# Unit 0's operands in smaller pieces: x^T in four loads, G in two column halves, high and low parts on three engines

## The chip, the core and the metric

The kernel runs on one core of a Trainium2 chip. The metric is the device time of one execution in microseconds, and of several executions the median. Engines are TensorE (PE), VectorE (DVE), ScalarE (ACT), GpSimd (POOL) and the queue that issues the loads (SP).

## What is computed

Eight graphs of 1024 nodes with 256 features pass through one attention-like layer with a norm in place of the softmax, then a residual and a layer norm:

```python
q = jnp.einsum('bnd,ed->bne', neuron_states, Wq)
k = jnp.einsum('bnd,ed->bne', neuron_states, Wk)
v = jnp.einsum('bnd,ed->bne', neuron_states, Wv)
rel = jnp.einsum('bnd,bmd->bnm', q, k)
rel = adjacency.T[None, :, :] * rel
rel = rel / jnp.linalg.norm(rel, axis=2, keepdims=True)
return jnp.einsum('bnm,bmd->bnd', rel, v)
# and around it: x = _layernorm(x + _L0_gnn_ref(x, adj, ...), axis=-1)
```

All data is fp32.

## The kernel before

The two projections q and k are folded into one 256x256 matrix G = Wq^T Wk, so that the scores are x G x^T. For each half graph (a unit, sixteen in all) the kernel computes y = G^T x^T for the unit's 512 columns (two tiles e=0,1 of 128x512), eight score tiles of 128x512 from y and x^T, the mask by adj, the sum over the nodes (zt) and a last product with Wv.

Every matmul operand but the weights of G is held as a high and a low part in the fast 32-bit matmul type: high is a cast, low is value minus high. A product is three matmuls: high by high, high by low, low by high. Casts are done by ScalarE (`to_hi`, line 509), subtractions by VectorE (`to_lo`, line 789), or by POOL for x^T and x of later units (lines 718, 726).

All engines run a program written out by hand, with semaphores between them. SP issues: the two halves of the weights Wq, Wk (`wqk`, line 249), x^T of unit pair 0 in two loads of 512 KB, one for each unit (`load_xt`, line 233: `raw0` has unit 0's columns for both halves d of the features, `raw1` unit 1's), then it waits for the first of these and issues adj and x (from line 254).

TensorE's head: six warm-up matmuls on zeros (`keep_warm(WARM[0])`, line 310; into a ring bank that nothing reads), G by four matmuls of 256 columns, plain fp32, in one PSUM bank (line 315; the trace has two passes for each, and so for each of the warm-up's), four more warm-up matmuls (line 318), then y of units 0 and 1 (`project_y`, line 325, four tiles of six matmuls), then unit 0's scores and sums. Each of ring's four PSUM banks is freed when its low part is made.

ScalarE's head casts the first x^T piece, then all of G, then three more pieces (`split_xt0`, line 511 on), then `fold`, a small constant, and y. VectorE's head makes low parts in the order piece 0, G, pieces 1 to 3 (line 793). A piece i is 128x512: feature half i % 2 of unit i // 2. POOL builds constants and then has nothing until x of unit 0 is cast.

`MT` is 8, `NT` 4, `KT` 2, `P` 128, `D` 256, `HALF` 512.

Of the kernel before, what the change touches and what calls it, by code (L numbers as in the profile page):

```python
# [5 lines left out]
F32 = mybir.dt.float32  # L6
F32R = mybir.dt.float32r
U32 = mybir.dt.uint32
ALU = mybir.AluOpType
# [14 lines left out]
COLS = HALF // QUAD  # L24
WARM = (6, 4)
ADDS = MT - 1
# [57 lines left out]
def build(nc, x, xT, adj, wqk, wvT, out):  # L84
    ctx = ExitStack()
    with ctx:  # L86
# [46 lines left out]
        fin = [bank(f"fin{i}") for i in range(2)]  # L133
        g_bank = fin[0]

        wqk_in = [sem(f"wqk_in{e}") for e in range(KT)]
        wv_in = sem("wv_in")
        adj_in = [sem(f"adj_in{m}") for m in range(MT)]
        raw_in = [sem(f"raw_in{i}") for i in range(2)]
        x_in = [sem(f"x_in{h}") for h in range(2)]  # L140
        stored = [sem(f"stored{h}") for h in range(2)]
# [12 lines left out]
        xt_hi_done = sem("xt_hi_done")  # L154
        xt0_lo_done = sem("xt0_lo_done")
        xt_lo_done = sem("xt_lo_done")
# [74 lines left out]
        def _(sp):  # L231
# [18 lines left out]
            for c in range(2):  # L250
                load_xt(c, 0)

# [11 lines left out]
            def next_xt(u, c):  # L264

                if at(u, 0):
                    sp.wait_ge(xt0_lo_done, 2 * c + 2)
                    load_xt(c, 2 * P)
                elif not at(u, UNITS - 2):
                    sp.wait_ge(xn_lo_done, u * 2 + (2 * c + 2))  # L270
                    load_xt(c, u * P + 2 * P)
# [28 lines left out]
        def _(pe):  # L300
# [4 lines left out]
            def keep_warm(count):  # L305
                for _ in range(count):
                    mm(ring[RING - 1][:, 0:P], sq[0][:, 0:P], sq[0][:, 0:P], True, True)

            pe.wait_ge(zeros_done, 1)
            keep_warm(WARM[0])  # L310
            for e in range(KT):
                pe.wait_ge(wqk_in[e], 16)
                for dt in range(KT):

                    last = mm(g_bank[:, dt * D:(dt + 1) * D], wqk_sb[:, e, 0, dt * P:(dt + 1) * P],
                              wqk_sb[:, e, 1, :], e == 0 and dt == 0, e == KT - 1, True)
            last.then_inc(g_done, 1)
            keep_warm(WARM[1])

            def wait_bank(order):  # L320

                if not before(order, RING):
                    pe.wait_ge(lo_done, order + (1 - RING))

            def project_y(w, kw, e):
                c = kw % 2
                xh, xl = xt_hi[kw // 2], xt_lo[kw // 2]
                if e == 0 and not before(w, 2):
                    pe.wait_ge(xt_hi_done, w * 2 + 2)
                    pe.wait_ge(xt_lo_done, w * 2 - 2)  # L330
                wait_bank(y_order(w, e))
                n_ = slice(c * HALF, (c + 1) * HALF)
                e_ = slice(e * P, (e + 1) * P)
                o = ring[y_bank(w, kw, e)][:, :]
                for d in range(KT):

                    first = before(w, 2) and e == 0
                    if first:
                        if at(w, 0) and d == 0:
                            pe.wait_ge(g_hi_done, 1)  # L340
                        pe.wait_ge(xt_hi_done, 2 * w + d + 1)
                    mm(o, g_hi[:, d, e_], xh[:, d, n_], d == 0, False)
                    if first:
                        pe.wait_ge(xt0_lo_done, 2 * w + d + 1)
                    mm(o, g_hi[:, d, e_], xl[:, d, n_], False, False)
                    if first and at(w, 0) and d == 0:
                        pe.wait_ge(g_lo_done, 1)
                    last = mm(o, g_lo[:, d, e_], xh[:, d, n_], False, d == KT - 1)
                last.then_inc(tile_full, 1)
# [150 lines left out]

            for w in range(2):
                for e in range(KT):
                    project_y(w, w, e)
            run_units(pe, first, unit, last)

        @block.scalar
        def _(act):
            def to_hi(dst, src):
                return nc.scalar.activation(dst, src, ACT.Copy)  # L509

            def split_xt0(i):
                if i % KT == 0:
                    act.wait_ge(raw_in[i // KT], 16)
                to_hi(xt_piece(xt_hi[0], i), raw_xt(i)).then_inc(xt_hi_done, 1)

            split_xt0(0)
            act.wait_ge(g_done, 1)
            to_hi(g_hi[:, :, :].rearrange("p k d -> p (k d)"), g_bank[:, :]).then_inc(g_hi_done, 1)
            for i in range(1, 4):
                split_xt0(i)  # L520
            act.wait_ge(fold_steps, 2 * QB)
# [153 lines left out]
        def _(pool):  # L675
# [90 lines left out]
            def last(u, k):  # L766
# [13 lines left out]
                inverse_deviation(u, k, 2, 4, u + 2)  # L780

            for i in range(2):
                split_xn(0, 0, i)
# [3 lines left out]
        def _(dve):  # L787
# [4 lines left out]
            nc.vector.memset(own_sum[:, :], 0.0).then_inc(zeros_done, 1)  # L792
            for i in range(4):
                if i == 1:
                    dve.wait_ge(g_hi_done, 1)
                    to_lo(g_lo[:, :, :].rearrange("p k d -> p (k d)"), g_bank[:, :],
                          g_hi[:, :, :].rearrange("p k d -> p (k d)")).then_inc(g_lo_done, 1)
                dve.wait_ge(xt_hi_done, i + 1)
                to_lo(xt_piece(xt_lo[0], i), raw_xt(i), xt_piece(xt_hi[0], i)).then_inc(xt0_lo_done, 1)

# [262 lines left out]
```

## Time and profile before

| what | us |
|---|---|
| median of 3 runs | 459.61 |
| the runs | 458.38, 459.61, 459.73 |
| the profiled execution | 458.43 |
| its span (first to last instruction) | 456.7 |
| PE busy in the span | 448.6 (98%) |
| DVE, ACT, POOL busy | 290.7, 238.0, 255.8 |

Times in the rows are us from the span's start. A row of the timeline begins with its start and the time it covers, then engine, line, operation and operands (result, then inputs), shapes and how many instructions the row merges; in brackets the idle time of the engine before it and what ended it. A matmul's recorded time reaches past the start of the next, as matmuls are pipelined; the distance of starts is the pace. PEld is the load of a matmul's stationary operand.

### The profile page before, as it was taken

How to read it: one execution, taken by the hardware profiler on the slowest of the kernel's cores; microseconds unless marked ns; L12 is line 12 of the kernel's file. 1: busy time of each engine (PE TensorE's matmuls, PEld its weight loads, DVE VectorE, ACT ScalarE, POOL GpSimd, SP SyncE). 2: the span in 40 equal slices, each digit the busy share in tenths (PEclk: the TensorE clock that was granted, in tenths of full speed). 3: DMA queues.
4: the chain of work that ended last, by engine and by line, in shares of the span. 5: the costliest groups of instructions: out<-in, count | busy, mean ns of one | idle time of the engine just before them, and what ended most of it. 6: DMA issues, size and time to landing. Idle time of an engine off the chain costs nothing.

```text
span 456.7 us, 7332 instructions
## 1 busy us (share of the span) xinstructions
PE 448.6 (98%) x2204; PEld 380.4 (83%) x2204; DVE 290.7 (64%) x634; ACT 238.0 (52%) x452; POOL 255.8 (56%) x222
## 2 busy tenths in 40 slices
PE   8999999999999999999999999999999999999994
PEld 7888888888888888888888888888888888888994
DVE  3656656666566666657666676566656676565874
ACT  4755365464554655555365454654556454554643
POOL 2593556735566555655637565574646735564542
PEclk9999999999999999999999999999999999999998
DMA  6910102304032031411213121131302313020022
GB/s 246 413 69 32 47 1 98 131 5 138 0 140 94 30 108 34 150 46 46 92 46 138 46 92 46 48 136 46 115 23 92 96 42 138 2 84 10 20 74 93
DMA packets 10963, 37.72 MB, mean 83 GB/s; under 512 B 1216, under 2 KB 1728, under 8 KB 10944
## 3 DMA queue, kind: packets, MB, share of 16 engines
q1 hardware_dynamic: 10800, 37.36, 23.4%
q8 instruction: 9, 0.15, 0.1%
q10 hardware_dynamic: 144, 0.13, 0.1%
q14 instruction: 10, 0.08, 0.1%
HBM read 29.10 MB, written 8.39 MB: 82 GB/s over the span
## 4 chain that ended last, share of the span: by engine, by line
PE 96%; DMA 1%; DVE 1%; issue 0%; ACT 0%; SPq 0%; POOLq 0%; POOL 0%
PE ring L303 48%; PE zt L303 39%; PE fin L303 9%; DMA raw<-xT 1%; SPq L249 0%; POOLq L86 0%; POOL rstd L703 0%; DVE xt_lo L789 0%; ACT xt_hi L509 0%; DVE g_lo L789 0%; ACT xo L662 0%; DVE xo L866 0%; DVE stats L876 0%; DVE meanvar L882 0%; DVE var_eps L886 0%
## 5 line engine op out<-in xcount | busy, mean ns | idle before, releaser
L711 POOL TENSOR_TENSOR sqsum<-sqsum,sq 128x512 f32<-128x512 f32 x112 | 145.4, 1298 | 146.2 <-ACT sq L566 145.9
L509 ACT ACTIVATE rel_hi<-ring 128x512 fp32r<-128x512 f32 x128 | 76.6, 599 | 200.5 <-DVE ring L806 200.2
L789 DVE TENSOR_TENSOR rel_lo<-ring,rel_hi 128x512 fp32r<-128x512 f32 x128 | 88.4, 691 | 105.7 <-ACT sq L566 101.8
L303 PE MATMUL zt<-rel_hi,xn_hi 128*128 128x512 f32 (+1 forms) x272 | 103.9, 382 | 0.0
L303 PE MATMUL zt<-rel_hi,xn_lo 128*128 128x512 f32 (+1 forms) x272 | 102.6, 377 | 0.0
L303 PE MATMUL zt<-rel_lo,xn_hi 128*128 128x512 f32 (+1 forms) x272 | 102.6, 377 | 0.0
L806 DVE TENSOR_TENSOR ring<-ring,adj_sb 128x512 f32<-128x512 f32 x128 | 88.2, 689 | 20.2 <-PE ring L303 19.4
L303 PE MATMUL ring<-y_hi,xt_hi 128*128 128x512 f32 x256 | 100.0, 391 | 0.0
L303 PE MATMUL ring<-y_lo,xt_hi 128*128 128x512 f32 x256 | 100.0, 390 | 0.0
L303 PE MATMUL ring<-y_hi,xt_lo 128*128 128x512 f32 x256 | 99.6, 389 | 0.0
L566 ACT ACTIVATE sq<-ring 128x512 f32<-128x512 f32 x112 | 66.6, 595 | 0.0
L303 PEld LDWEIGHTS zt<-rel_hi,xn_hi 128*128 128x128 f32 x272 | 51.2, 188 | 9.8
L303 PEld LDWEIGHTS zt<-rel_hi,xn_lo 128*128 128x128 f32 x272 | 51.2, 188 | 9.4
L303 PEld LDWEIGHTS zt<-rel_lo,xn_hi 128*128 128x128 f32 x272 | 51.2, 188 | 9.0
L303 PEld LDWEIGHTS ring<-y_hi,xt_lo 128*128 128x128 f32 x256 | 48.1, 188 | 10.2
L303 PEld LDWEIGHTS ring<-y_hi,xt_hi 128*128 128x128 f32 x256 | 48.2, 188 | 9.1
L303 PEld LDWEIGHTS ring<-y_lo,xt_hi 128*128 128x128 f32 x256 | 48.2, 188 | 8.9
L303 PE MATMUL fin<-wv_hl,zt_hi 128*128 128x256 f32 x240 | 44.1, 281 | 0.0
L303 PEld LDWEIGHTS fin<-wv_hl,zt_hi 128*128 128x128 f32 x240 | 39.1, 190 | 2.4
L866 DVE SCALAR_TENSOR_TENSOR xo<-fin,rnorm,xo 128x256 f32<-128x256 f32 x60 | 26.9, 470 | 18.8 <-POOL rnorm L698 12.1
L726 POOL TENSOR_TENSOR xn_lo<-raw,xn_hi 128x512 fp32r<-128x512 f32 x28 | 36.3, 1295 | 0.0
L718 POOL TENSOR_TENSOR xt_lo<-raw,xt_hi 128x512 fp32r<-128x512 f32 x28 | 36.2, 1294 | 0.0
(64 smaller groups left out, 482.6 us busy)
## 6 DMA issues: line engine op xcount, KB each, us to landing
raw<-xT SPq DMA_DIRECT2D x16, 512.0 KB, 3.4
xo<-x SPq DMA_DIRECT2D x16, 512.0 KB, 3.4
out<-xo SPq DMA_DIRECT2D x15, 512.0 KB, 2.6
raw<-x SPq DMA_DIRECT2D x14, 512.0 KB, 3.3
adj_sb<-adj SPq DMA_DIRECT2D x8, 512.0 KB, 7.7
wqk_sb<-wqk SPq DMA_DIRECT2D x2, 256.0 KB, 2.8
out<-xo SPq DMA_DIRECT2D x3, 128.0 KB, 1.9
wv_raw<-wvT SPq DMA_DIRECT2D x1, 256.0 KB, 7.4
```

The source lines that it names most:

```text
L303: return nc.tensor.matmul(o, l, r, start=start, stop=stop, skip_group_check=shared)
L509: return nc.scalar.activation(dst, src, ACT.Copy)
L566: nc.scalar.activation(dst[:, :], ring[s_bank(u, k, j)][:, :], ACT.Square).then_inc(squared, 1)
L711: nc.gpsimd.tensor_tensor(sqsum[h][:, :], sqsum[h][:, :], sq[(ADDS * h + j - 1) % 2][:, :], ALU.add).then_inc(added, 1)
L718: nc.gpsimd.tensor_tensor(xt_piece(xt_lo[nb], i), raw_xt(i), xt_piece(xt_hi[nb], i).bitcast(F32), ALU.subtract).then_inc(xt_lo_done, 1)
L726: nc.gpsimd.tensor_tensor(xn_piece(xn_lo, i), raw_xn(u, i), xn_piece(xn_hi, i).bitcast(F32), ALU.subtract).then_inc(xn_lo_done, 1)
L789: return nc.vector.tensor_tensor(dst, src, hi.bitcast(F32), ALU.subtract)
L806: nc.vector.tensor_tensor(t, t, adj_sb[:, j, (k % 2) * HALF:(k % 2 + 1) * HALF], ALU.mult).then_inc(masked, 1)
L866: nc.vector.scalar_tensor_tensor(t, fin_of(w, n), rnorm[h][:, n:n + 1], t, ALU.mult, ALU.add).then_inc(x_added, 1)
```

## The change

In words:

- Loads: each of the two x^T loads becomes two of 256 KB, one for each piece. The even pieces have semaphores of their own (`xt0_in`), the odd ones keep `raw_in`.
- G: the right operand is cut in two column halves c of 128, and each half goes to a PSUM bank of its own (`fin0`, `fin1`); for each e the halves follow each other, and `g_done` counts each half.
- Warm-up: four matmuls ahead of G, none behind.
- Casts: VectorE copies x^T piece 0 to its high part; ScalarE casts G's halves, then pieces 1 to 3, the first of them after VectorE's copy.
- Low parts: VectorE takes G's first half, piece 0, G's second half, piece 2; POOL takes pieces 1 and 3. Each has its own semaphore (`xt0_lo_done`), and SP's next x^T loads wait on these.
- y of unit 0 (`first_y`): the two tiles' twelve matmuls are interleaved in the order in which the operands are made. In `project_y`, now for unit 1 on, the product with g_lo stands ahead of that with xt_lo.

```diff
-WARM = (6, 4)
+WARM = 4
...
             for c in range(2):
-                load_xt(c, 0)
+                for d in range(KT):
+                    sp.dma_start(raw_xt(2 * c + d), xT_rows[c * P:(c + 1) * P, d * HALF:(d + 1) * HALF]
+                                 ).then_inc(raw_in[c] if d else xt0_in[c], 16)
...
-                    sp.wait_ge(xt0_lo_done, 2 * c + 2)
+                    sp.wait_ge(xt0_lo_done[2 * c], 1)
+                    sp.wait_ge(xt0_lo_done[2 * c + 1], 1)
...
-            keep_warm(WARM[0])
+            keep_warm(WARM)
             for e in range(KT):
                 pe.wait_ge(wqk_in[e], 16)
-                for dt in range(KT):
-
-                    last = mm(g_bank[:, dt * D:(dt + 1) * D], wqk_sb[:, e, 0, dt * P:(dt + 1) * P],
-                              wqk_sb[:, e, 1, :], e == 0 and dt == 0, e == KT - 1, True)
-            last.then_inc(g_done, 1)
-            keep_warm(WARM[1])
+                for c in range(2):
+                    for dt in range(KT):
+
+                        last = mm(g_bank(c)[:, dt, :], wqk_sb[:, e, 0, dt * P:(dt + 1) * P],
+                                  wqk_sb[:, e, 1, c * P:(c + 1) * P], e == 0 and dt == 0, e == KT - 1, True)
+                    if e == KT - 1:
+                        last.then_inc(g_done, 1)
...
+            def first_y():
+
+                def part(e, d, g, xx, start=False, stop=False):
+                    return mm(ring[y_bank(0, 0, e)][:, :], g[:, d, e * P:(e + 1) * P], xx[:, d, 0:HALF], start, stop)
...
-            for w in range(2):
-                for e in range(KT):
-                    project_y(w, w, e)
+            first_y()
+            for e in range(KT):
+                project_y(1, 1, e)
...
-            split_xt0(0)
-            act.wait_ge(g_done, 1)
-            to_hi(g_hi[:, :, :].rearrange("p k d -> p (k d)"), g_bank[:, :]).then_inc(g_hi_done, 1)
-            for i in range(1, 4):
-                split_xt0(i)
+            for c in range(2):
+                act.wait_ge(g_done, c + 1)
+                to_hi(g_half(g_hi, c), g_bank(c)).then_inc(g_hi_done, 1)
+
+            for i in range(1, 2 * KT):
+                if i == 1:
+                    act.wait_ge(xt_hi_done, 1)
+                act.wait_ge(raw_in[i // KT] if i % KT else xt0_in[i // KT], 16)
                 to_hi(xt_piece(xt_hi[0], i), raw_xt(i)).then_inc(xt_hi_done, 1)
...
+            for i in (1, 3):
+                pool.wait_ge(xt_hi_done, i + 1)
+                nc.gpsimd.tensor_tensor(xt_piece(xt_lo[0], i), raw_xt(i), xt_piece(xt_hi[0], i).bitcast(F32),
+                                        ALU.subtract).then_inc(xt0_lo_done[i], 1)
...
+            dve.wait_ge(xt0_in[0], 16)
+            nc.vector.tensor_copy(xt_piece(xt_hi[0], 0), raw_xt(0)).then_inc(xt_hi_done, 1)
+            g_split(0)
+            xt0_split(0)
+            g_split(1)
+            xt0_split(2)
```

TensorE, from the weights of G to y of unit 0, before. `fin` holds G, `ring0` and `ring1` the y tiles e=0 and e=1, and the brackets name the semaphores waited for:

```order
L303 MATMUL fin0<-wqk_sb 128x256 [waits wqk_in1]
L303 MATMUL fin0<-wqk_sb 128x256
L303 MATMUL ring3<-sq0 128x128 x4
L303 MATMUL ring0<-xt_hi0,g_hi 128x512 [waits xt_hi_done,g_hi_done]
L303 MATMUL ring0<-xt_lo0,g_hi 128x512 [waits xt0_lo_done]
L303 MATMUL ring0<-xt_hi0,g_lo 128x512 [waits g_lo_done]
L303 MATMUL ring0<-xt_hi0,g_hi 128x512 [waits xt_hi_done]
L303 MATMUL ring0<-xt_lo0,g_hi 128x512 [waits xt0_lo_done]
L303 MATMUL ring0<-xt_hi0,g_lo 128x512
```

The same place after:

```order
L312 MATMUL fin0<-wqk_sb 128x128 [waits wqk_in1]
L312 MATMUL fin0<-wqk_sb 128x128
L312 MATMUL fin1<-wqk_sb 128x128 x2
L312 MATMUL ring0<-xt_hi0,g_hi 128x512 [waits xt_hi_done,g_hi_done]
L312 MATMUL ring0<-xt_hi0,g_lo 128x512 [waits g_lo_done]
L312 MATMUL ring1<-xt_hi0,g_hi 128x512 [waits g_hi_done]
L312 MATMUL ring0<-xt_hi0,g_hi 128x512 [waits xt_hi_done]
L312 MATMUL ring0<-xt_hi0,g_lo 128x512
L312 MATMUL ring1<-xt_hi0,g_hi 128x512
L312 MATMUL ring0<-xt_lo0,g_hi 128x512 [waits xt0_lo_done0]
L312 MATMUL ring1<-xt_lo0,g_hi 128x512
```

The warm-up behind G is gone, and the products with xt_lo moved from the second and fifth place to the seventh and later.

ScalarE at the head, before:

```order
L509 ACTIVATE xt_hi0<-raw0 128x512 [waits raw_in0]
L509 ACTIVATE g_hi<-fin0 128x512 [waits g_done]
L509 ACTIVATE xt_hi0<-raw0 128x512
L509 ACTIVATE xt_hi0<-raw1 128x512 [waits raw_in1]
L509 ACTIVATE xt_hi0<-raw1 128x512
```

And after:

```order
L542 ACTIVATE g_hi<-fin0 128x2x128 [waits g_done]
L542 ACTIVATE g_hi<-fin1 128x2x128 [waits g_done]
L542 ACTIVATE xt_hi0<-raw0 128x512 [waits raw_in0,xt_hi_done]
L542 ACTIVATE xt_hi0<-raw1 128x512 [waits xt0_in1]
L542 ACTIVATE xt_hi0<-raw1 128x512 [waits raw_in1]
```

G, in two operations, moved ahead of the first x^T piece that ScalarE casts, and piece 0 left this engine.

## Rows read from the trace of the kernel before

**Rows 1.** The page's shares of the chain, and the chain's pieces at the head.
```profile
PE 96%; DMA 1%; DVE 1%; issue 0%; ACT 0%; SPq 0%; POOLq 0%; POOL 0%
...
1.71 5.18 DMA raw<-xT
```

**Rows 2.** TensorE's busy time by stretch: stretch, length, busy, instructions, clock, DMA share, GB/s.
```profile
9.60:446.00 436.40, 436.40 (x2141) 1.00 0.23 79
```

**Rows 3.** Timeline of TensorE and its weight loads, 8.0 to 11.5.
```profile
8.08 0.50 PE L303 MATMUL ring<-xt_hi,g_hi 128*128 128x512 f32 x1 [0.46 <-ACT g_hi L509]
...
8.92 0.19 PEld L303 LDWEIGHTS ring<-xt_hi,g_lo 128*128 128x128 f32 x1 [0.41 <-DVE g_lo L789]
...
9.52 0.19 PEld L303 LDWEIGHTS ring<-xt_lo,g_hi 128*128 128x128 f32 x1 [0.30 <-DVE xt_lo L789]
...
10.09 0.40 PE L303 MATMUL ring<-xt_hi,g_hi 128*128 128x512 f32 x1
...
11.24 0.39 PE L303 MATMUL ring<-xt_hi,g_lo 128*128 128x512 f32 x1
```

**Rows 4.** Timeline of ScalarE, 6 to 10.
```profile
6.91 0.63 ACT L509 ACTIVATE xt_hi<-raw 128x512 fp32r<-128x512 f32 x1 [4.83 <-DMA raw<-xT]
7.45 0.58 ACT L509 ACTIVATE g_hi<-fin 128x512 fp32r<-128x512 f32 x1
7.92 1.66 ACT L509 ACTIVATE xt_hi<-raw 128x512 fp32r<-128x512 f32 x3
9.48 0.30 ACT L509 ACTIVATE fold<-sqsum 128x128 fp32r<-128x128 f32 x1
```

**Rows 5.** Timeline of TensorE, warm-up and G, windows between 1 and 7.5.
```profile
1.12 2.93 PE L303 MATMUL ring<-sq 128*128 128x128 f32 x12 [1.12 <-DVE own_sum L792]
...
4.27 1.06 PE L303 MATMUL fin<-wqk_sb 128*128 128x256 f32 x2
...
6.13 0.59 PE L303 MATMUL fin<-wqk_sb 128*128 128x256 f32 x2
...
6.35 1.08 PEld L303 LDWEIGHTS ring<-sq 128*128 128x128 f32 x8
```

**Rows 6.** Timeline of VectorE, 7 to 9.
```profile
7.57 0.69 DVE L789 TENSOR_TENSOR xt_lo<-raw,xt_hi 128x512 fp32r<-128x512 f32 x1 [6.47 <-ACT xt_hi L509]
8.18 0.68 DVE L789 TENSOR_TENSOR g_lo<-fin,g_hi 128x512 fp32r<-128x512 f32 x1
```

**Rows 7.** Issues on SP's timeline, then single issues with us from issue to landing.
```profile
0.80 0.86 SPq L249 DMA_DIRECT2D wqk_sb<-wqk  x2
1.71 0.90 SPq L233 DMA_DIRECT2D raw<-xT  x2
...
9.38 0.56 SPq L246 DMA_DIRECT2D adj_sb<-adj  x1
...
wqk_sb<-wqk SPq DMA_DIRECT2D x1, 256.0 KB, 2.7
...
wqk_sb<-wqk SPq DMA_DIRECT2D x1, 256.0 KB, 2.9
...
raw<-xT SPq DMA_DIRECT2D x1, 512.0 KB, 5.2
...
raw<-xT SPq DMA_DIRECT2D x1, 512.0 KB, 5.9
...
adj_sb<-adj SPq DMA_DIRECT2D x1, 512.0 KB, 7.3
```

**Rows 8.** Busy times by stretch, all engines; the 1.00 behind POOL is the granted clock.
```profile
4.00:5.00 1.00, 1.00 (x4) 0.82 (x3) 0.00 (x0) 0.00 (x0) 0.66 (x3) 1.00 0.87 279
6.00:7.00 1.00, 1.00 (x8) 0.92 (x7) 0.00 (x0) 0.09 (x1) 0.00 (x0) 1.00 0.97 397
```

**Rows 9.** Timeline of POOL at 15.65, and VectorE's smallest subtraction at 38.1.
```profile
15.65 2.53 POOL L726 TENSOR_TENSOR xn_lo<-xo,xn_hi 128x512 fp32r<-128x512 f32 x2 [10.93 <-ACT xn_hi L509]
...
38.12 0.17 DVE L789 TENSOR_TENSOR colsum_hl<-colsum,colsum_hl 128x16 fp32r<-128x16 f32 x1
```

**Rows 10.** Timeline of VectorE, 19.8 to 20.1: the mask of unit 0's fourth score tile.
```profile
19.90 0.70 DVE L806 TENSOR_TENSOR ring<-ring,adj_sb 128x512 f32<-128x512 f32 x1
```

More of the change, by code:

```diff
@@ L133, in build, with g_half, g_bank @@
         fin = [bank(f"fin{i}") for i in range(2)]
-        g_bank = fin[0]
+        def g_half(t, c):
+            return t[:, :, c * P:(c + 1) * P]
+        def g_bank(c):
+            return fin[c][:, 0:D].rearrange("p (k d) -> p k d", k=KT)
         wqk_in = [sem(f"wqk_in{e}") for e in range(KT)]
@@ L139, in build @@
         raw_in = [sem(f"raw_in{i}") for i in range(2)]
+        xt0_in = [sem(f"xt0_in{i}") for i in range(2)]
         x_in = [sem(f"x_in{h}") for h in range(2)]
@@ L154, in build @@
         xt_hi_done = sem("xt_hi_done")
-        xt0_lo_done = sem("xt0_lo_done")
+        xt0_lo_done = [sem(f"xt0_lo_done{i}") for i in range(2 * KT)]
         xt_lo_done = sem("xt_lo_done")
@@ L323, in wait_bank @@
                     pe.wait_ge(lo_done, order + (1 - RING))
+            def first_y():
+                def part(e, d, g, xx, start=False, stop=False):
+                    return mm(ring[y_bank(0, 0, e)][:, :], g[:, d, e * P:(e + 1) * P], xx[:, d, 0:HALF], start, stop)
+                xh, xl = xt_hi[0], xt_lo[0]
+                pe.wait_ge(g_hi_done, 1)
+                pe.wait_ge(xt_hi_done, 1)
+                part(0, 0, g_hi, xh, start=True)
+                pe.wait_ge(g_lo_done, 1)
+                part(0, 0, g_lo, xh)
+                pe.wait_ge(g_hi_done, 2)
+                part(1, 0, g_hi, xh, start=True)
+                pe.wait_ge(xt_hi_done, 2)
+                part(0, 1, g_hi, xh)
+                part(0, 1, g_lo, xh)
+                part(1, 1, g_hi, xh)
+                pe.wait_ge(xt0_lo_done[0], 1)
+                part(0, 0, g_hi, xl)
+                part(1, 0, g_hi, xl)
+                pe.wait_ge(g_lo_done, 2)
+                part(1, 0, g_lo, xh)
+                part(1, 1, g_lo, xh)
+                pe.wait_ge(xt0_lo_done[1], 1)
+                part(0, 1, g_hi, xl, stop=True).then_inc(tile_full, 1)
+                part(1, 1, g_hi, xl, stop=True).then_inc(tile_full, 1)
             def project_y(w, kw, e):
@@ L335, in project_y @@
                 for d in range(KT):
-                    first = before(w, 2) and e == 0
+                    first = at(w, 1) and e == 0
                     if first:
-                        if at(w, 0) and d == 0:
-                            pe.wait_ge(g_hi_done, 1)
-                        pe.wait_ge(xt_hi_done, 2 * w + d + 1)
+                        pe.wait_ge(xt_hi_done, KT + d + 1)
                     mm(o, g_hi[:, d, e_], xh[:, d, n_], d == 0, False)
+                    mm(o, g_lo[:, d, e_], xh[:, d, n_], False, False)
                     if first:
[L344 to L348, printed above, removed]
+                        pe.wait_ge(xt0_lo_done[KT + d], 1)
+                    last = mm(o, g_hi[:, d, e_], xl[:, d, n_], False, d == KT - 1)
                 last.then_inc(tile_full, 1)
@@ L792, in _, with g_split, xt0_split @@
             nc.vector.memset(own_sum[:, :], 0.0).then_inc(zeros_done, 1)
[L793 to L797, printed above, removed]
-                dve.wait_ge(xt_hi_done, i + 1)
-                to_lo(xt_piece(xt_lo[0], i), raw_xt(i), xt_piece(xt_hi[0], i)).then_inc(xt0_lo_done, 1)
+            def g_split(c):
+                dve.wait_ge(g_hi_done, c + 1)
+                to_lo(g_half(g_lo, c), g_bank(c), g_half(g_hi, c)).then_inc(g_lo_done, 1)
+            def xt0_split(i):
+                dve.wait_ge(xt_hi_done, i + 1)
+                to_lo(xt_piece(xt_lo[0], i), raw_xt(i), xt_piece(xt_hi[0], i)).then_inc(xt0_lo_done[i], 1)
+            dve.wait_ge(xt0_in[0], 16)
[4 more added lines that the diff above has]
+            xt0_split(2)
             def mask(u, k, j):
```

3 lines of the change are left out of this document (removed).

## The prediction

> **What bounds the kernel now.** I read the chain of work that ended last first: 96% of the span is TensorE, and at the head the chain is issue of the weight loads, the load of x^T from 1.71 to 6.89, a ScalarE cast, two VectorE subtractions, and then only TensorE [rows 1]. The busy time by stretch says how complete that is: from 9.60 to 446.00 TensorE is busy for all 436.40 us [rows 2]. So nothing after 9.6 us can be won unless the matmuls start sooner, and whatever they start sooner is won whole, if no other engine and no load becomes late. The one place to look at is what TensorE does before 9.6.
>
> The y matmuls of unit 0 are that place. The first starts at 8.08, after a wait for g_hi; the third waits 0.41 more for g_lo and the fifth 0.30 for xt_lo of the second piece [rows 3]. From 10.09 to 11.24 five matmuls pass, 0.23 each, with no wait. The twelfth starts at 11.24 [rows 3]. Eleven steps of 0.23 from 8.08 would have put it at 10.6, so 0.65 us are stalls, and the rest is the late start.
>
> Why 8.08? ScalarE waits for raw (the first x^T load) until 6.91, casts one piece, then g_hi at 7.45 for 0.58, then three more pieces [rows 4]. G itself was there at about 6.7: the last of its passes starts at 6.34 (the row at 6.13 holds two, 0.21 apart, and ends at 6.72) [rows 5]. G stood for 0.7 us in ScalarE's queue behind a piece that came late. VectorE then made xt_lo before g_lo, at 7.57 and 8.18 [rows 6].
>
> **The change part by part.** I put unit 0's head on a clock of its own and compare the start of the twelfth y matmul, since after it both kernels have twelve y matmuls of unit 1 and then the same stream.
>
> Loads. Both weight halves are issued as now, and x^T follows from 1.71 as four loads in place of two. SP took 0.45 for each issue, so the last ends at about 3.5, well ahead of the wait for raw at 6.9 that holds adj back [rows 7]. No adj load is pushed. Before, weights landed at 0.80+2.7=3.5 and, by the row of 2.9, at 4.1; raw landed at 1.71+5.2=6.9 and its second half at 2.16+5.9=8.1 [rows 7]. No row shows a quarter of x^T. The first cannot land before 4.1, where the weights ahead of it do, and hardly after 6.9, where twice its bytes now do; I take the middle, 5.5, since it is half the bytes between the two. The second quarter stays at 6.9, the third lies between 6.9 and 8.1 (7.5), the fourth at 8.1. The weight loads have the very shape of the quarters (128 rows of 2 KB, 256 KB) and landed 0.6 apart, so small pieces do not look slow.
>
> The Trainium skill, "DMA: Bandwidth & Descriptors", section Bandwidth, speaks against the change: it asks for batches of 1 MiB or more. The rows just named do not bear that out for pieces queued behind each other; what it would cost if it held is the last rival.
>
> Warm-up and G. Six warm-up matmuls (twelve passes, 0.21 apart from 1.12 on [rows 5]) become four, which end at 2.8, and TensorE rests until the weights land at 3.5. Before, G's first pass started at 3.84 behind the warm-up's last, now it can at 3.5. A G pass of 256 columns took 0.43 at 4.27 and 0.21 at 6.13, though the granted clock reads 1.00 in both stretches [rows 5, 8]: the passes say 1.2 and 2.4 GHz, with the rise at about 5.8. A 128-column pass costs 0.21 at the lower level and 0.13 at the upper (eight at 6.35 in 1.08) [rows 5]. G is now sixteen 128-column passes. Eight for e=0 run from 3.5 to 5.2, the four of e=1 and the first half start at 5.2, 5.4, 5.6 and 5.8, and the last has 0.38 to its end, as now: the first half of G is done at 6.2. The second half's four start 0.13 apart, the last at 6.34: done at 6.7. The four warm-up matmuls behind G go; they cost nothing before, as TensorE waited 0.46 after them [rows 3].
>
> Casts. g_hi of one half is 128x256. Its bounds are 0.30, the 128x128 fold, and 0.58, the whole [rows 4]; by columns I take 0.39. So g_hi's first half runs 6.25 to 6.64, the second 6.75 to 7.14. The first x^T piece is now copied by VectorE, between 0.17 (16 columns) and 0.69 (a 512-column subtraction) [rows 6, 9]; from 5.5 it ends by 6.2 at the latest and hides behind G. If its load came at 6.9 it would not; that is a rival. ScalarE casts the second piece behind g_hi, starting 0.1 ahead of the cast before it as its rows do: 7.03 to 7.65. It also waits for VectorE's copy; behind it stand two pieces, fold and y_hi, which have time.
>
> The stream. Matmul 1 needs g_hi's first half and the copy: 6.69. Matmul 2 needs g_lo's first half, a 128x256 subtraction between 0.17 and 0.69, by columns 0.41: 6.66 to 7.07, so 7.13. Matmul 3 at 7.36 (g_hi's second half is there at 7.14). Matmul 4 needs the second piece: 7.70. Then 0.23 each: 7.93, 8.15, and 8.38 for the first with xt_lo, which VectorE has at 7.7. Matmul 9, at 8.84, wants g_lo's second half, done about 8.05. Matmul 11, at 9.29, wants xt_lo of the second piece, now on POOL: 7.68 plus the 1.27 of a POOL subtraction is 8.95, and POOL had nothing to do until 15.65 [rows 9]. Slack 0.3; a POOL operation 0.4 longer would cost 0.1. Matmul 12 starts at 9.52. Unit 1's y needs the third piece at 9.75 (cast by 8.2), the fourth at 10.43 (cast by 8.75), its xt_lo from POOL at 10.9 (8.97+1.27=10.25). No wait.
>
> **The sum.** 11.24 - 9.52 = 1.72 us: 1.39 from the earlier first matmul and 0.33 of the 0.65 of stalls. If the two 128x256 operations cost their upper ends, matmul 4 comes 0.2 later; at their lower ends 0.1 earlier, since the second piece's load at 6.9 plus 0.63 of cast stays. So 1.5 to 1.8.
>
> What is late next? The first scores start at 12.47 and need both y_lo. Now both y tiles fill together, at 9.68 and 9.91; ScalarE takes 0.6 and VectorE 0.69 for each, so the second y_lo is there at about 11.6, slack 0.9. The masks need adj: mask 3 runs at 19.90 [rows 10] and its adj load lands at 9.38+7.3=16.7 [rows 7]. 3.2 us of slack against 1.7. xn_lo on POOL starts about 14 and POOL is free at 10.3. Everything later follows TensorE, so the 1.72 should reach the end.
>
> The profiled execution took 458.43 us (span 456.7 and 1.7 around it), so my sum gives 456.7. The other runs were 458.38, 459.61 and 459.73, so executions come in two groups 1.2 apart, two each; nothing I have read tells them apart. From the median 459.61 the sum gives 457.9. I forecast between the two, a little nearer the second: 457.5. About 0.3%, 1.4 us, is what a measurement of this kernel can tell from no change, and my 1.72 lies just above it.
>
> **Rivals.**
> *The clock rises later.* Before, TensorE was busy without a break from 1.12 until the passes sped up at 5.8. Now it rests from 2.8 to 3.5, and again for moments between 6.7 and 7.7. If the rise comes at 7 or later, G's halves end 0.25 and 0.5 later; g_hi's second half stands ahead of the second piece on ScalarE, and matmul 4 moves from 7.70 to 8.25. After that each us at the lower level costs half a us. With the rise at 9.3 the loss is 0.55+0.5, the gain 0.7: 458.5. For it: the rest is new. Against: it is 0.7 us in 5. The Trainium skill, "TensorE: Matmul & The Clock Gate", What's actually happening, says that the throttled state is the default and activity releases it, and that the point varies from run to run; the rows show one point only.
> *The same, and the kernel becomes slower.* From a rise at 10.6 on (0.55+2.35/2=1.72) the gain is gone. At 12.7 the loss is 2.8: 460.2. Against: from 7.7 on the matmuls follow each other with no gap.
> *The first quarter lands no sooner than the half.* At 6.9 the copy ends by 7.5, g_lo stands behind it on VectorE and the second piece waits for it on ScalarE: matmul 4 at 8.4, a gain of 1.0: 458.2. For it: no row shows half of such a load landing ahead of the whole.
> *Small loads pay their fixed part in turn.* Two more at 2.1 (2.7 less the 0.6 between landings) put the last quarter at 12.3, its xt_lo at 14.2 and matmul 18 at 14.3 instead of 10.9: 3.4 lost, 460.9. Against: the 0.6 itself.
>
> **How the numbers follow.** Forecast 0.58, later clock 0.22, late first quarter 0.12, clock much later 0.05, loads in turn 0.03. Given the two groups of executions, the forecast clears 1.4 us in 0.42 of its 0.58, the later clock in 0.03, the late quarter in 0.04: faster 0.49. Slower by over 1.4: 0.02 of the clock and 0.03 of the loads, 0.05. The rest, 0.46, is within. Range: 455.9 (456.7 with 0.8 for a better draw and an earlier landing) to 459.4 (458.5 with 0.9 for the other group).
>
> **What would show it.** The first y matmul near 6.7 and the twelfth near 9.5; the copy of the first piece over by 6.2; no wait of TensorE on POOL; g_hi's halves at 6.25 and 6.75; TensorE busy whole from 9.6 on; the passes' spacing halving near 5.8. A first y matmul near 7.6 points to the late quarter, y matmuls 0.45 apart to the clock, waits for adj in unit 0 to something I hold for impossible.

## The result, and the profile after

| | before | changed |
|---|---|---|
| median of 20 runs | 459.34 | 457.25 |
| lowest and highest | 457.52, 461.88 | 456.05, 457.82 |
| profiled execution | 458.43 | 457.24 |
| its span | 456.7 | 455.5 |

The ratio is 0.9948, interval 0.9937 to 0.996: faster by 0.5%, or 2.1 us between the medians. The two profiled executions differ by only 1.2 us. The first question is therefore where the other 0.9 us are.

The chain of work at the head of the changed kernel (start, us, what) answers to [rows 1]:

```profile
1.71 4.86 DMA raw<-xT
6.57 0.02 issue
6.59 0.44 DVE xt_hi L839
7.03 0.14 issue
7.17 4.84 PE ring L312 x19
```

In this profile it goes from the first quarter of x^T over VectorE's copy straight to TensorE. The two subtractions and the ScalarE cast of before are off it. TensorE's busy time by stretch (stretch, length, busy, instructions, clock, DMA share, GB/s) answers to [rows 2] and is again whole:

```profile
9.60:445.00 435.40, 435.40 (x2138) 1.00 0.23 80
```

So no mask waits for adj and nothing is given back later. What is between is in the timeline of the head, all engines, for [rows 3 to 6]:

```profile
3.54 3.29 PE L312 MATMUL fin<-wqk_sb 128*128 128x128 f32 x16 [0.34 <-DMA wqk_sb<-wqk]
...
6.41 0.83 ACT L542 ACTIVATE g_hi<-fin 128x256 fp32r<-128x256 f32 x2 [4.33 <-PE fin L312]
6.59 0.43 DVE L839 CAST xt_hi<-raw 128x512 fp32r<-128x512 f32 x1 [5.48 <-DMA raw<-xT]
6.94 0.42 DVE L825 TENSOR_TENSOR g_lo<-fin,g_hi 128x256 fp32r<-128x256 f32 x1
...
7.17 0.47 PE L312 MATMUL ring<-xt_hi,g_hi 128*128 128x512 f32 x1 [0.34 <-DVE xt_hi L839]
...
7.27 0.33 SPq L252 DMA_DIRECT2D adj_sb<-adj  x1
7.34 1.82 ACT L542 ACTIVATE xt_hi<-raw 128x512 fp32r<-128x512 f32 x3
...
8.13 3.01 POOL L816 TENSOR_TENSOR xt_lo<-raw,xt_hi 128x512 fp32r<-128x512 f32 x2 [3.38 <-ACT xt_hi L542]
...
9.77 0.62 PE L312 MATMUL ring<-xt_lo,g_hi 128*128 128x512 f32 x2
...
10.24 0.40 PE L312 MATMUL ring<-xt_hi,g_hi 128*128 128x512 f32 x1
```

The first y matmul starts at 7.17, the pair at 9.77 holds the eleventh and the twelfth, and the thirteenth is at 10.24; the twelfth starts at 10.01, where before it was at 11.24 [rows 3]. SP issues adj when the second quarter has landed, at 7.27, and ScalarE casts that piece at 7.34.

**One number explains the profiles.** I took the start of the twelfth y matmul from every profile of this study and compared it with that execution's time:

| kernel | first y | twelfth y | time | time less twelfth |
|---|---|---|---|---|
| before, first profile | 8.08 | 11.24 | 458.43 | 447.2 |
| before, second profile | 9.13 | 12.31 | 459.52 | 447.2 |
| changed, first | 7.17 | 10.01 | 457.24 | 447.2 |
| changed, second | 7.23 | 10.50 | 457.76 | 447.3 |
| changed, x^T in two loads | 8.17 | 10.82 | 458.03 | 447.2 |
| before, x^T in four loads | 7.38 | 10.55 | 457.75 | 447.2 |
| before, x^T in row halves, second try | 9.43 | 12.59 | 459.80 | 447.2 |
| changed, quarter between the weights | 7.15 | 10.06 | 457.24 | 447.2 |
| changed, six warm-ups | 6.69 | 9.50 | 456.69 | 447.2 |
| changed, y tile by tile | 7.37 | 11.35 | 458.55 | 447.2 |
| changed, low parts on VectorE | 7.08 | 10.33 | 457.52 | 447.2 |
| changed, x^T on ScalarE's queue | 7.80 | 11.09 | 458.30 | 447.2 |
| changed, two queues | 7.41 | 10.33 | 457.57 | 447.2 |

The rest of the program is 447.2 us in each of the thirteen, to within 0.1. (A fourteenth profile is left out, the first try with row halves: there the clock was low past the twelfth.) Among these thirteen the time differs by the head alone. That the other executions spread for the same reason is likely but not shown: of the kernel before two were profiled, at 458.43 and 459.52, and its runs reach from 457.52 to 461.88. Since each profile is one draw, the kernels are compared below by their medians and ratios, and the profiles tell why.

### The profile page after: what moved, and what is told of

Its sections match the earlier page's. It is cut to its first block, busy times and chain, and to the rows that moved or that the text cites. A ratio compares the mean times of both kernels' runs of the same rounds, so it can differ in the third digit from the quotient of the medians.

```text
span 455.5 us, 7331 instructions
## 1 busy us (share of the span) xinstructions
PE 447.3 (98%) x2200; PEld 379.3 (83%) x2200; DVE 290.7 (64%) x634; ACT 238.2 (52%) x452; POOL 259.1 (57%) x224
## 4 chain that ended last, share of the span: by engine, by line
PE 97%; DMA 1%; DVE 0%; issue 0%; SPq 0%; POOLq 0%; POOL 0%; ACT 0%
PE ring L312 49%; PE zt L312 39%; PE fin L312 9%; DMA raw<-xT 1%; SPq L255 0%; POOLq L86 0%; POOL rstd L735 0%; ACT xo L694 0%; DVE xo L910 0%; DVE xt_hi L839 0%; DVE stats L920 0%; DVE meanvar L926 0%; DVE var_eps L930 0%; DVE shift L942 0%
## 5 line engine op out<-in xcount | busy, mean ns | idle before, releaser
L850 DVE TENSOR_TENSOR ring<-ring,adj_sb 128x512 f32<-128x512 f32 x128 | 88.3, 690 | 20.1 <-PE ring L312 19.4
L910 DVE SCALAR_TENSOR_TENSOR xo<-fin,rnorm,xo 128x256 f32<-128x256 f32 x60 | 26.9, 471 | 18.8 <-POOL rnorm L730 12.1
```

The costliest lines, as they stand in the source:

```text
L850: nc.vector.tensor_tensor(t, t, adj_sb[:, j, (k % 2) * HALF:(k % 2 + 1) * HALF], ALU.mult).then_inc(masked, 1)
L910: nc.vector.scalar_tensor_tensor(t, fin_of(w, n), rnorm[h][:, n:n + 1], t, ALU.mult, ALU.add).then_inc(x_added, 1)
```

## Experiments

All ratios are against runs of the kernel before that were measured beside them; these have medians of 459.36, 459.32, 459.11 and 459.34.

### The same two kernels again

No edit. For the kernel before:

> The kernel before, unchanged, for a second profile. Its 20 runs have their median at 459.34, 0.9 above the profiled 458.43, and reach from 457.5 to 461.9, while the changed kernel's 20 stay within 456.05 and 457.82. Theory A (the head's length varies): the start of the twelfth y matmul, 11.24 in the first profile, is another one here by about as much as this execution's time differs from 458.43, because the x^T load lands at another time than 6.9 or the clock rises at another time than 5.8. Theory B (the spread comes from elsewhere, as the store at the end): the twelfth is again within 0.2 of 11.24 whatever the time is. Ratio to before 1.000.

Measured: median 459.49 of 12 runs, ratio 1.0006 (0.9998 to 1.0015). The profiled execution took 459.52, and its chain at the head reads

```profile
1.71 6.24 DMA raw<-xT
7.94 0.02 issue
7.97 0.64 ACT xt_hi L509
8.60 0.02 issue
8.63 0.69 DVE xt_lo L789
```

The first x^T load was issued at 1.71 as in [rows 7] and landed at 7.95, not 6.9. Every step behind it is 1.05 to 1.07 later and none is longer: ScalarE 7.97 for 6.91, VectorE 8.63 for 7.57, twelfth y matmul 12.31 for 11.24. Theory A. Of the 24 runs of before beside it two are below 458.9 and the median is 459.36, so this is near the usual execution and my first profile was a lucky one. In the two profiled executions the difference was the landing of one load; that the two groups which I saw in four executions were a usual and a lucky landing follows only if the others behaved like these two.

> The changed kernel, unchanged, for a second profile and a second interval. The first gave 0.9948 (0.9937 to 0.996), 2.4 us, though the two profiles differ by only 1.2 us in span. Theory A: the ratio is again near 0.995 and the head is again near the first profile's (twelfth y matmul at 10.0), so it is the kernel before whose head is usually longer than its first profile shows. Theory B: the ratio comes out nearer 0.9974 (1.2 us).

Measured: median 457.21, ratio 0.9955 (0.9942 to 0.9968), profiled 457.76 with the twelfth y matmul at 10.50. Theory A again: the changed kernel is near its first profile. This profile shows another thing, in TensorE's timeline:

```profile
7.23 0.77 PE L312 MATMUL ring<-xt_hi,g_hi 128*128 128x512 f32 x1
7.80 0.65 PE L312 MATMUL ring<-xt_hi,g_lo 128*128 128x512 f32 x1
8.25 0.82 PE L312 MATMUL ring<-xt_hi,g_hi 128*128 128x512 f32 x2
8.90 0.40 PE L312 MATMUL ring<-xt_hi,g_lo 128*128 128x512 f32 x1
```

The first matmuls are 0.57 and 0.45 apart and their recorded times 0.77 and 0.65; later ones are 0.23 apart at 0.40. G's passes were all at the slow pace, and ScalarE cast the second half at 7.61 where in the first profile it was 6.86. Here the clock's rise came only after 8.25, and the twelfth was 0.5 later than in the first profile, though the quarters had landed 0.3 to 0.4 sooner (copy at 6.25, adj issued at 6.89). So the chain of this execution's head is another one. It leaves x^T out and goes over the first weights and all sixteen passes of G:

```profile
0.81 2.94 DMA wqk_sb<-wqk
3.80 3.78 PE fin L312 x16
```

The changed kernel's head is thus bound by x^T in one of its profiles and by the weights and the pace of G in the other, and the two ends lie close together.

### The loads alone, and all but the loads

The kernel before with four loads:

```diff
-                load_xt(c, 0)
+                for d in range(KT):
+                    sp.dma_start(raw_xt(2 * c + d), xT_rows[c * P:(c + 1) * P, d * HALF:(d + 1) * HALF]
+                                 ).then_inc(raw_in[c] if d else xt0_in[c], 16)
...
-                if i % KT == 0:
-                    act.wait_ge(raw_in[i // KT], 16)
+                act.wait_ge(raw_in[i // KT] if i % KT else xt0_in[i // KT], 16)
```

> The kernel before with the four loads alone: ScalarE waits for each piece's own load. Theory A (loads earn little by themselves): the first cast starts 0.3 earlier, at 6.6, g_hi and the first y matmul 0.3 earlier, but the second piece lands 0.4 later; twelfth y matmul between 11.0 and 11.3, ratio 0.9993 to 1.000. Theory B: small loads make landings regular, the spread of the kernel before shrinks with them, and the ratio falls to 0.997.

Measured: median 457.83, lowest 457.51, highest 458.21; ratio 0.9971 (0.9959 to 0.9982). Its ScalarE at the head, and the adj issue that tells when the second quarter had landed:

```profile
6.21 0.63 ACT L512 ACTIVATE xt_hi<-raw 128x512 fp32r<-128x512 f32 x1 [4.13 <-DMA raw<-xT]
6.75 0.58 ACT L512 ACTIVATE g_hi<-fin 128x512 fp32r<-128x512 f32 x1
7.22 1.66 ACT L512 ACTIVATE xt_hi<-raw 128x512 fp32r<-128x512 f32 x3
...
6.89 0.33 SPq L247 DMA_DIRECT2D adj_sb<-adj  x1
```

Theory B. The loads alone are worth 1.5 us between the medians (1.3 by the ratio), and the profile shows two ways in which they do it: the first piece is there at 6.2, and both quarters, the same bytes as the whole load, are there at 6.9. No other edit of the change is needed for that.

The changed kernel with two loads:

```diff
-                for d in range(KT):
-                    sp.dma_start(raw_xt(2 * c + d), xT_rows[c * P:(c + 1) * P, d * HALF:(d + 1) * HALF]
-                                 ).then_inc(raw_in[c] if d else xt0_in[c], 16)
+                load_xt(c, 0)
...
-            dve.wait_ge(xt0_in[0], 16)
+            dve.wait_ge(raw_in[0], 16)
```

> The changed kernel with x^T in two loads of 512 KB again; all else as changed. In the first profile of the changed kernel the first quarter landed at 6.6 and the second at 7.3, where the first half of x^T before landed at 6.9. Theory A (the four loads earn little): VectorE's copy starts at 6.9 and ends at 7.35, the second piece is cast to 8.0 and the fourth y matmul comes at 8.05, as it did with quarters (8.03): same time within 0.2 us, ratio to before 0.995. Theory B, my prediction's: the earlier first piece carries the gain, and without it 0.7 us of it go: 0.9965.

Measured: median 458.35, ratio 0.9988 (0.9977 to 0.9999), with 3 of 12 runs between 459.5 and 459.7 and one at 460.0. VectorE's copy starts at 7.59 in the profile, when the load has landed. Theory B, and by more than it gave: 1.1 us of the gain go between the medians, 1.5 by the ratios. Everything but the loads is worth 1.0 us between the medians alone, the loads 1.5 alone, both together 2.1. By the ratios it is 0.12%, 0.29% and 0.45 to 0.52%, which nearly add up. So the loads are the larger part by both counts, and whether the parts overlap is not shown.

### Is it the number of loads, or their shape?

Before, with each x^T load cut by partitions:

```diff
-                load_xt(c, 0)
+                for h in range(2):
+                    r = slice(h * 64, (h + 1) * 64)
+                    sp.dma_start(raw[c][r, :], xT_rows[c * P + h * 64:c * P + (h + 1) * 64, :]
+                                 ).then_inc(raw_in[c] if h else xt0_in[c], 16)
...
+                    act.wait_ge(xt0_in[i // KT], 16)
                     act.wait_ge(raw_in[i // KT], 16)
```

> The kernel before with each x^T load cut by partitions (64 rows of 4 KB each, two loads) rather than by columns; ScalarE waits for both. So there are four loads of 256 KB again, but the packets stay 4 KB and nothing is used sooner than the whole half of x^T. Four loads by columns alone gave 0.9971. Theory A (an earlier landing of the first piece is what pays): no piece can be used sooner, ScalarE starts at 7.3 to 8.0 as before, ratio 0.9995 to 1.000. Theory B (the size of the packets matters: 2 KB land sooner than 4 KB for the same bytes): 1.000 too, with the landing at 7.6 to 8.0. Theory C (the number of loads matters): both land by 6.9 to 7.2, ratio about 0.998.

Measured: median 460.74, ratio 1.0038, slower than any theory had. The timeline tells why:

```profile
7.82 1.28 ACT L513 ACT_TABLE_LOAD   x1 [7.82 <-DMA raw<-xT]
9.12 0.63 ACT L513 ACTIVATE xt_hi<-raw 128x512 fp32r<-128x512 f32 x1
...
10.28 0.49 PE L307 MATMUL ring<-xt_hi,g_hi 128*128 128x512 f32 x1 [3.06 <-ACT g_hi L513]
...
12.63 0.63 PE L307 MATMUL ring<-xt_hi,g_hi 128*128 128x512 f32 x1
13.06 0.63 PE L307 MATMUL ring<-xt_lo,g_hi 128*128 128x512 f32 x1
```

ScalarE's table load, which in the other profiles of the kernel before starts at 0.8, here came only at 7.82, when both loads had landed (the second at 7.75), and so on the path. The edit that moved it is the second wait ahead of the first cast: with one wait, in the next run, it is at 0.8 again. Then TensorE, after resting 3.06 us, ran y at 0.43 from start to start. Here the granted clock does show it (stretch, length, busy, clock, DMA, GB/s):

```profile
10.00:11.50 1.50, 1.11 (x4) 1.00 1.02 385
12.50:15.00 2.50, 2.50 (x7) 0.50 1.03 395
15.50:18.00 2.50, 2.50 (x13) 1.00 1.03 413
```

The clock was still at 2.4 GHz when y began, fell to 1.2 after 11.5 and was back by 15.5. The Trainium skill, "TensorE: Matmul & The Clock Gate", What's actually happening, has both levels, with the rate following recent activity; this trace agrees, 0.43 against 0.23 from start to start. The row halves say nothing yet on loads, so they were run again with one semaphore for both:

```diff
-                    act.wait_ge(xt0_in[i // KT], 16)
-                    act.wait_ge(raw_in[i // KT], 16)
+                    act.wait_ge(raw_in[i // KT], 32)
```

> The row halves once more, now with one wait of ScalarE for both loads (a count of 32 on one semaphore), so that its table load stays at 0.8 and does not come behind the wait, where it put 1.3 us on the path at 7.8. Four loads of 256 KB, packets of 4 KB. Theory A (the packet size decides when the first 512 KB have landed): they land at 7.5 to 8.0, as in the two profiles with two loads of 4 KB packets that came with times near the median, and the ratio is 1.000 or a little above, since the issues take 0.6 each. Theory B (the number of loads decides): they land at 6.9 to 7.2, as with four loads by columns, ratio about 0.998.

Measured: median 458.95, ratio 1.0005 (0.9994 to 1.0016); ScalarE's first cast at 8.26 in the profile, whose time of 459.80 is above its median. Theory A against B: four loads by rows win nothing, four by columns 1.3 us, so the number of loads is not the reason. Part of the difference is no matter of landing: by columns ScalarE casts the first piece when it is there, by rows it waits for both loads. For the landing itself the packets' size is the difference that I named, but not the only one: these issues took 0.6 each for 0.45, and a row half moves 64 partitions. Which of the three it is stays open. What is shown is that 512 KB as two column quarters of 2 KB packets were there at 6.8 to 7.4 in the six profiles that issue all four in a row behind the weights, and as 4 KB packets at 6.9 to 8.2 in five.

### The order of y, POOL, and the warm-up

The changed kernel with unit 0's y in the old order:

```diff
-                part(0, 0, g_lo, xh)
-                pe.wait_ge(g_hi_done, 2)
-                part(1, 0, g_hi, xh, start=True)
+                pe.wait_ge(xt0_lo_done[0], 1)
+                part(0, 0, g_hi, xl)
+                pe.wait_ge(g_lo_done, 1)
+                part(0, 0, g_lo, xh)
...
+                pe.wait_ge(xt0_lo_done[1], 1)
+                part(0, 1, g_hi, xl)
+                part(0, 1, g_lo, xh, stop=True).then_inc(tile_full, 1)
```

> The changed kernel with unit 0's y matmuls in the order of before (tile by tile, each product with xt_lo second). The fifth matmul then waits for xt_lo of the second piece, which POOL has only at about 9.3 (8.13 plus 1.3 after 7.97). Theory A (the interleaving hides POOL's subtraction): TensorE waits from 8.3 to 9.4 with seven matmuls left, the twelfth at 11.0 in place of 10.0 and the time is 0.9 to 1.0 us longer, ratio 0.997. Theory B (loads alone set the time): under 0.3 us, ratio 0.9955.

Measured: median 458.35, ratio 0.9984 (0.9975 to 0.9994), against 0.9955 with the interleaving: 1.1 us between the medians, 1.3 by the ratios. TensorE's waits in its profile (who for whom, us, times, longest) hold the one that the interleaving hides:

```profile
PE ring L312 <- POOL xt_lo L815: 0.5, 1, 0.5
PE ring L312 <- DVE xt_lo L824: 0.2, 1, 0.2
```

TensorE's loads of stationary operands (PEld) waited 0.9 and 0.6 for the same two. Theory A. The price holds for low parts that POOL makes; the old order with all of them on VectorE was not run.

The changed kernel with all low parts on VectorE:

```diff
-            for i in (1, 3):
-                pool.wait_ge(xt_hi_done, i + 1)
-                nc.gpsimd.tensor_tensor(...).then_inc(xt0_lo_done[i], 1)
...
             g_split(1)
-            xt0_split(2)
+            for i in (1, 2, 3):
+                xt0_split(i)
```

> The changed kernel with all four low parts of x^T on VectorE again. There POOL's two took 1.5 us each and ended near 9.6 and 11.1. On VectorE, with 0.6 from start to start, the second piece's is done by 9.0, the fourth's by 10.3, and y_lo starts at 10.8 as with POOL. Theory A (POOL is only relief, the third engine pays nothing): the same time within 0.2 us, ratio 0.9955. Theory B (VectorE becomes the late one): g_lo or y_lo come later and it costs 0.3 us or more, 0.996 or above.

Measured: median 457.39, ratio 0.9964 (0.9951 to 0.9977). Not told apart from the changed kernel, nor theory A from B: the interval holds both of their ratios. Of the words "on three engines", the third is not shown to pay. VectorE makes the last three pieces in 1.90 us, and TensorE waits for none of them:

```profile
8.33 1.90 DVE L821 TENSOR_TENSOR xt_lo<-raw,xt_hi 128x512 fp32r<-128x512 f32 x3
```

In the changed kernel's first profile VectorE has one piece left after 8 us, and it takes long:

```profile
8.56 1.43 DVE L825 TENSOR_TENSOR xt_lo<-raw,xt_hi 128x512 fp32r<-128x512 f32 x1 [0.28 <-ACT xt_hi L542]
```

That is 1.43 in place of 0.69, while POOL's two subtractions run from 8.13 to 11.14 (1.30 and 1.76 us). In all eight profiles in which POOL takes pieces 1 and 3 VectorE needs 1.16 to 1.45 for this piece, and 0.69 where POOL takes none. So the helper slows the engine that it is to relieve; what the two contend for is not shown.

The changed kernel with six warm-up matmuls:

```diff
-WARM = 4
+WARM = 6
```

> The changed kernel with six warm-up matmuls ahead of G, as before the change, so that TensorE has no rest between 1.12 and the end of G. The passes sped up at 5.8, 5.4 and 4.8 us in three profiles with six, at 6.2, 8.4 and 6.2 in three with four. Theory A (the rest delays the rise): it comes before 7 in this profile and the ratio falls by 0.2 to 0.4 us, to 0.9945 or below. Theory B (the moment varies by itself): no difference beyond 0.1 us, or a loss of 0.1 to 0.2, as G's first pass starts behind the warm-up's last at 3.8 in place of 3.5.

Measured: median 457.14, ratio 0.9959 (0.9946 to 0.9972), the same as with four. In its profile G's halves were cast from 5.65 on, and what y waited for was the copy of the first piece, at 6.12, as in the changed kernel's first profile:

```profile
5.65 0.83 ACT L542 ACTIVATE g_hi<-fin 128x256 fp32r<-128x256 f32 x2 [3.56 <-PE fin L312]
6.12 0.43 DVE L839 CAST xt_hi<-raw 128x512 fp32r<-128x512 f32 x1 [5.01 <-DMA raw<-xT]
...
6.69 0.47 PE L312 MATMUL ring<-xt_hi,g_hi 128*128 128x512 f32 x1 [0.63 <-DVE xt_hi L839]
```

That profile is the fastest seen, 456.69, but the median does not follow. The record of the granted clock begins with its first rise, where the starts come closer together: between 4.4 and 6.7 us in the seven profiles with six warm-up matmuls ahead of G, and between 5.2 and 9.0 in the seven with four. So the rise tends to be later with four, as theory A has it, while the time is the same, as theory B has it: 457.14 against 457.21 and 457.25.

### Loads at another place

The first quarter between the weights:

```diff
             for e in range(KT):
                 sp.dma_start(wqk_sb[:, e, :, :], wqk[:, e, :, :]).then_inc(wqk_in[e], 16)
+                load_piece(0, e)
+            for d in range(KT):
+                load_piece(1, d)
```

> The changed kernel with the first x^T quarter issued between the two weight loads and the second right after them. In the profiles so far the data of the head flow at 16 to 24 KB per 0.25 us less from 3.5 to 4.75, when the first x^T packets come, than before and after. Theory A (loads still end the head): the first quarter lands by 5.5 and the second by 6.9, the second weight load by 5.3; the fourth y matmul at 7.75 to 8.0, gain 0 to 0.3 us over the changed kernel, ratio 0.9945 to 0.995. Theory B (G then comes too late): G's second part waits for its weights past 5.3, g_hi comes later and the kernel loses 0.3 us or more, ratio above 0.996.

Measured: median 458.80, ratio 0.9989 (0.9978 to 1.0001), though the profiled execution took 457.24. In it the second weight load landed at 1.71+4.2=5.9 and G waited:

```profile
5.96 1.16 PE L315 MATMUL fin<-wqk_sb 128*128 128x128 f32 x8 [0.50 <-DMA wqk_sb<-wqk]
```

Theory B, by more than it gave: 1.6 us over the changed kernel's median. The profile is a good draw and does not show this loss: G waited half a us, but its eight passes behind the wait took 1.16 and the twelfth y matmul was at 10.06, near the 10.01 of the changed kernel's first profile. Where the 1.6 us of the median are stays open.

Unit 0's quarters on ScalarE's queue from 0.8:

```diff
+            for d in range(KT):
+                nc.scalar.dma_start(raw_xt(d), xT_rows[0:P, d * HALF:(d + 1) * HALF]
+                                    ).then_inc(raw_in[0] if d else xt0_in[0], 16)
```

> The changed kernel with unit 0's two x^T quarters issued from ScalarE's queue at 0.8, beside the weights on SP's, so that both streams run from the start. Theory A (the first x^T packets' slow stretch, 3.5 to 4.75, is paid early and beside the weights): the quarters land by 5.5 and 6.2, the fourth y matmul is then bound by g_hi's second half at about 7.3 in place of 8.0, and 0.5 us are won over the changed kernel, ratio 0.9945. Theory B (the weights land later by as much): G starts at 4.2 or later in place of 3.5, its halves are done 0.7 later and the kernel is 0.3 to 0.7 us slower than the changed one, ratio 0.9965.

Measured: median 458.68, ratio 0.9994 (0.9986 to 1.0003). The load side did what theory A said. The DMA traffic of the changed kernel

```profile
3.50:4.00 0.50, 1.00 1.17 156
4.00:4.50 0.50, 1.00 0.57 156
4.50:5.00 0.50, 1.00 0.55 193
```

and with two queues (stretch, length, clock, DMA share, GB/s)

```profile
3.50:4.00 0.50, 1.00 0.94 348
4.00:4.50 0.50, 1.00 1.04 401
4.50:5.00 0.50, 1.00 1.07 381
```

But the weights were among them:

```profile
wqk_sb<-wqk SPq DMA_DIRECT2D x1, 256.0 KB, 3.5
...
4.36 2.85 PEld L311 LDWEIGHTS fin<-wqk_sb 128*128 128x128 f32 x13 [1.46 <-DMA wqk_sb<-wqk]
...
7.33 0.38 ACT L541 ACTIVATE g_hi<-fin 128x256 fp32r<-128x256 f32 x1 [4.32 <-PE fin L311]
```

G started 0.8 later than in the changed kernel's first profile, its first half was cast 0.9 later, and it ended at 8.14 in place of 6.82. Of these 1.3 us 0.8 are the weights and 0.5 the pace: here all sixteen passes were slow. The first piece of x^T was copied at 4.55 and waited nearly three us for G. Theory B.

A try to have both: the even quarters on ScalarE's queue behind its table load, six warm-ups:

```diff
+            act.wait_ge(zeros_done, 1)
+            to_hi(touch[:, :], sq[0][:, 0:NT])
+            for c in range(2):
+                nc.scalar.dma_start(raw_xt(2 * c), xT_rows[c * P:(c + 1) * P, 0:HALF]
+                                    ).then_inc(xt0_in[c], 16)
```

> A try for a version ahead of both: the changed kernel with six warm-up matmuls, and with x^T's even quarters (feature half 0) issued from ScalarE's queue right after its table load (a four-column cast of zeros is put ahead to fetch the table), at about 2.3, the odd ones from SP's queue behind the weights. From 3.5 to 5.0 one queue moved 156 to 240 GB/s, at the change from weights to x^T; with x^T on a second queue from 0.8 it was 350 to 400, but the weights landed 0.8 and 1.4 later and G with them. Theory A (starting x^T on the second queue at 2.3 keeps the rate and leaves the weights nearly where they were): first weights by 3.7, first two quarters by 6.0, fourth y matmul at 7.5 to 7.7, 0.3 to 0.6 us ahead of the changed kernel, ratio 0.994 to 0.9945. Theory B (the weights slip again, or G's end alone sets the start): ratio 0.9955 or above.

Measured: median 457.35, ratio 0.9957 (0.9944 to 0.997): no better than the changed kernel. ScalarE's queue did not wait for the cast: it issued at 1.11, while the table was being loaded, and the first weights landed at 0.81+3.3=4.1, the second at 5.3. Theory B. No version here is shown to beat the changed kernel.

Three parts of the change were not run by themselves: G in two halves, VectorE's copy of the first piece, and the order of g_lo and xt_lo in the later y tiles. What each of them is worth is not shown.

## Why the prediction held, and where its steps missed

The forecast was 457.5 and the measured median 457.25; the range held it. Faster by over 0.3% had 0.49, and the gain was 0.45 to 0.52%. By its own steps:

- **The bound** (TensorE whole from 9.6 on, so the head alone counts, and what starts sooner is won whole): shown by the constant 447.2 in thirteen profiles.
- **The base.** This is the step that failed most: "executions come in two groups 1.2 apart, two each; nothing I have read tells them apart". The row that tells them apart is the landing of raw: 6.9 in my profile, 7.95 in the second. I made the sum against a twelfth matmul at 11.24 where the median of 459.34 stands for one near 12.1 (an estimate: 459.34 less 447.2), and weighed the groups alike where the usual one is by far the larger. The sum of 1.72 was 1.23 between the first profiles and is 2.3 against the second profile of before. That the forecast came so near the median is luck: my base was too early, my landing of the first quarter too early as well, and the two errors partly cancel; from the median the sum gave 457.9, and 457.5 was a choice between two bases.
- **The first quarter at 5.5**: it landed at 6.57, and at 6.23 in the second profile, mis-sized by 0.7 to 1.1. The first landing is nearer to the rival of the late quarter (6.9, 0.12) than to the forecast, the second about between. The first y matmul came at 7.17 in place of 6.69, behind the copy.
- **The second quarter at 6.9**: 7.27 and 6.89. In the first profile it moved matmul 4 from 7.70 to 8.03; in the second the quarter was in time, and the late clock moved it to 8.57.
- **Small loads pay their fixed part in turn**: refuted. The last quarter landed at 8.5 and not at 12.3, and the four loads are worth 1.1 to 1.5 us, as much as any other part that was tried. I had counted nothing for the whole 512 KB landing sooner, since I took 6.9 for the second quarter and for the single load; against the second profile of before, 7.95, it came 0.7 to 1.1 sooner.
- **G's end**: its first pass alone took 0.37 and the rise came at 6.2, so the halves were cast at 6.41 and 6.86 in place of 6.25 and 6.75; a fast 128-column pass then took 0.11, not the 0.13 that I read from a row of weight loads.
- **Operations I had to bound**: 0.38 for the 128x256 casts (0.39 taken), 0.42 for the 128x256 subtractions (0.41), 0.43 for the copy (0.17 to 0.69). POOL's two subtractions took 1.30 and 1.76 in place of 1.27 each, and VectorE's beside them 1.43 in place of 0.69, at no cost.
- **The later clock** (0.22): it came in one of the two profiles. In the second TensorE ran G and the first y matmuls at the slow pace and lost 0.5, near the 0.55 of the rival. As a loss of medians it is not shown, since six warm-ups measure the same.
- **What is late next**: nothing, as said; TensorE is busy whole from 9.60 on.

## What to carry to other kernels

When a kernel has a head that ends with a load and then one saturated engine, take the start of that engine's stream from two or three profiles before making any sum: here the draw of one landing moved it by 1.1 us, as much as half the change. Cut the first load into the pieces in which it is used. And order the first products by when their operands are ready; here that was worth 1.1 us, with POOL making two of the low parts, while POOL's help itself was worth nothing that could be measured. Work given to a second engine can slow the first: time both beside each other.

## What the runs showed of the hardware that I had not expected

- The same 512 KB landed at 6.9, 7.6 and 7.95 as one load of 4 KB packets and at 6.8 to 7.4 as two column quarters of 2 KB packets. Two row halves (4 KB packets) landed at 7.8 and 8.2. Which property of the loads does it is open.
- On one queue the traffic between 3.5 and 4.5, where weights give way to x^T, was 156 GB/s in the changed kernel's first profile and 238 and 246 in its second. With x^T on a second queue from the start it was 348 and 401 GB/s. A second queue is no priority: the first two quarters landed 2.0 and 1.3 sooner than in the first profile, the weights 0.8 and 1.5 later.
- A VectorE subtraction of 128x512 took 0.69 alone and 1.16 to 1.45 while POOL subtracted tiles of the same kind; POOL's second one took 1.74 to 1.76 in place of 1.3.
- After a wait of TensorE of 3.06 us y began at 2.4 GHz and then ran at 1.2 GHz from about 12 to 15, which cost some 1.4 us (seven starts 0.43 apart and not 0.23). In the head the granted clock reads 1.00 also where the passes are at half pace (0.43 and 0.21 in [rows 5]), so there the distance of starts is the row to read.
- With two waits ahead of ScalarE's first function its table load of 1.28 us came at 7.82, behind the loads, and so on the path; with one wait it came at 0.8.
